# Attended sums of 14 of 64 units moved from TensorE and VectorE to DMAs, GpSimd and ScalarE

## What was changed

The last unit of each of the first 14 superblocks (units 3, 7, ... 55) no longer goes through `spread_attn` and `attended_sum`. Instead, SyncE issues eight DMAs that copy its eight rows of the f32 attention from `attn` over 64 partitions each, behind the load of unit 4j + 12; GpSimd multiplies the 128 x 800 elements with `kept` in one instruction; ScalarE sums the four pairs with four activations, one behind the ReLUs of each of units 4j + 8 to 4j + 11. The waits on the sums are counted anew.

```diff
@@ -40,6 +40,11 @@
 GAP_WARMUPS = 2
 COPIES = 3
 TILE_ROWS = 8
+
+OTHER = tuple(SB_START[j] + SB_UNITS - 1 for j in range(SUPERBLOCKS - 3))
+OTHER_SUMS = {SB_START[j] + 2 * SB_UNITS + c: (j, c) for j in range(len(OTHER)) for c in range(UNIT_PAIRS)}
+OTHER_ROWS = 2 * (SB_UNITS - 1)
+BROADCAST_AFTER = {min(SB_START[j] + DELAY + LOAD_SLOTS - 1, UNITS - 1): j for j in range(len(OTHER))}
 
 FREE_AT = UNITS - DELAY
 
@@ -107,6 +112,9 @@
         attn = sb("attn", [128, SEQ])
         rest = sb("rest", [128, SEQ])
         parts = sb("parts", [128, 2, SEQ], BF16)
+        spread_attn_sb = sb("spread_attn_sb", [128, UNIT_PAIRS, SEQ])
+        product_sb = sb("product_sb", [128, UNIT_PAIRS, SEQ])
+        act_scratch = sb("act_scratch", [128, SEQ])
         hist_sum = sb("hist_sum", [128, HALF])
         attended = sb("attended", [128, HALF])
         bias_columns = sb("bias_columns", [128, HALF])
@@ -135,6 +143,9 @@
         def superblock(unit):
             j = sum(start <= unit for start in SB_START) - 1
             return j, unit - SB_START[j]
+
+        def spread_before(unit):
+            return unit - sum(other < unit for other in OTHER)
 
         def attn_banks(unit):
             return key_ps if unit > FREE_AT and (unit - FREE_AT) % 2 == 1 else attn_ps
@@ -175,6 +186,10 @@
         inv_ready = sem("inv_ready")
         split_steps = sem("split_steps")
         parts_ready = sem("parts_ready")
+        attn_made = sem("attn_made")
+        attn_broadcast = sem("attn_broadcast")
+        product_made = sem("product_made")
+        product_summed = sem("product_summed")
         attn_spread = sem("attn_spread")
         attn_summed = sem("attn_summed")
         bn_steps = sem("bn_steps")
@@ -209,12 +224,23 @@
                 sp.dma_start(history[:, slot, :, :, :].rearrange("f h p s -> f (h p s)"),
                              hist_dram[unit, :, :]).then_inc(batch_landed[slot], 16)
 
+            def broadcast(j):
+                sp.wait_ge(attn_made, j + 1)
+                wait(sp, product_made, j)
+                for c in range(UNIT_PAIRS):
+                    for h in range(2):
+                        row = 32 * c + OTHER_ROWS + h
+                        sp.dma_start(spread_attn_sb[64 * h:64 * h + 64, c, :],
+                                     attn[row:row + 1, :].unsqueeze(1).to_broadcast([1, 64, SEQ])).then_inc(attn_broadcast, 16)
+
             hist_quads = hist_dram[0, :, :].rearrange("f (h p s) -> f h p s", h=2, p=4)
             sp.dma_start(history[:, 0, :, 0:2, :], hist_quads[:, :, 0:2, :]).then_inc(first_quad_landed, 16)
             sp.dma_start(history[:, 0, :, 2:4, :], hist_quads[:, :, 2:4, :]).then_inc(batch_landed[0], 16)
             sp.dma_start(candT[:, :, :, :].rearrange("f h g v -> f (h g v)"), cand_dram).then_inc(cand_landed, 16)
             for unit in range(1, UNITS):
                 load(unit)
+                if unit in BROADCAST_AFTER:
+                    broadcast(BROADCAST_AFTER[unit])
                 if unit == LOAD_SLOTS - 1:
                     sp.dma_start(params[:, EARLY:PARAMS], params_dram[:, EARLY:PARAMS]).then_inc(late_landed, 16)
             sp.wait_ge(result_ready, 2)
@@ -258,23 +284,37 @@
 
             def split(j):
                 bank = j % 2
-                done = 4 * j
+                done = 3 * j
                 pool.wait_ge(inv_ready, j + 1)
                 wait(pool, parts_ready, j)
+
+                wait(pool, attn_broadcast, 16 * 2 * UNIT_PAIRS * min(j, len(OTHER)))
                 pool.tensor_scalar(attn[:, :], weights[:, bank, :], inv_sum[:, bank:bank + 1], 1.0,
-                                   ALU.mult, ALU.mult).then_inc(split_steps, 1)
+                                   ALU.mult, ALU.mult).then_inc(attn_made, 1)
                 pool.tensor_scalar(part_a[:, :], weights[:, bank, :], inv_sum[:, bank:bank + 1], param("keep1"),
                                    ALU.mult, ALU.mult).then_inc(split_steps, 1)
+                pool.wait_ge(attn_made, j + 1)
+                pool.wait_ge(split_steps, done + 1)
+                pool.tensor_tensor(rest[:, :], attn[:, :], part_a[:, :], ALU.subtract).then_inc(split_steps, 1)
                 pool.wait_ge(split_steps, done + 2)
-                pool.tensor_tensor(rest[:, :], attn[:, :], part_a[:, :], ALU.subtract).then_inc(split_steps, 1)
-                pool.wait_ge(split_steps, done + 3)
                 pool.tensor_scalar(part_b[:, :], rest[:, :], param("keep2"), 1.0,
                                    ALU.mult, ALU.mult).then_inc(split_steps, 1)
-                pool.wait_ge(split_steps, done + 4)
+                pool.wait_ge(split_steps, done + 3)
 
                 if j >= 2:
-                    pool.wait_ge(attn_spread, SB_START[j - 1])
+                    pool.wait_ge(attn_spread, spread_before(SB_START[j - 1]))
                 pool.tensor_tensor(parts[:, bank, :], rest[:, :], part_b[:, :], ALU.subtract).then_inc(parts_ready, 1)
+
+            def multiply(j):
+                first = 2 * OTHER[j] % KEPT_SLOTS
+                pool.wait_ge(attn_broadcast, 16 * 2 * UNIT_PAIRS * (j + 1))
+                pool.wait_ge(masked_summed, UNIT_PAIRS * (OTHER[j] + 1))
+
+                wait(pool, product_summed, UNIT_PAIRS * j)
+                pool.tensor_tensor(product_sb[:, :, :].rearrange("p c s -> p (c s)"),
+                                   spread_attn_sb[:, :, :].rearrange("p c s -> p (c s)"),
+                                   kept[:, first:first + 2, :, :].rearrange("p g v s -> p (g v s)"),
+                                   ALU.mult).then_inc(product_made, 1)
 
             def constants():
                 pool.wait_ge(late_landed, 16)
@@ -305,6 +345,8 @@
                     mask(j + 2)
                 if j == 1:
                     constants()
+                if j < len(OTHER):
+                    multiply(j)
 
         @block.scalar
         def _(act):
@@ -318,6 +360,13 @@
                     for v in range(2):
                         act.activation(hidden[:, g % HID_SLOTS, v, :], banks[:, v, at * SEQ:(at + 1) * SEQ], ACT.Relu,
                                        bias=query[:, 2 * g + v:2 * g + v + 1]).then_inc(relu_done, 1)
+
+            def product_sum(j, c):
+                col = UNIT_PAIRS * OTHER[j] + c
+                act.wait_ge(product_made, j + 1)
+                wait(act, product_summed, UNIT_PAIRS * j + c)
+                act.activation(act_scratch[:, :], product_sb[:, c, :], ACT.Copy,
+                               accum_out=attended[:, col:col + 1]).then_inc(product_summed, 1)
 
             def exponent(j):
                 bank = j % 2
@@ -361,6 +410,8 @@
                 if unit + 1 in SCORED_IN:
                     exponent(SCORED_IN[unit + 1])
                 relu(unit)
+                if unit in OTHER_SUMS:
+                    product_sum(*OTHER_SUMS[unit])
                 if unit == UNITS - 2:
                     exponent(LAST - 1)
 
@@ -447,7 +498,7 @@
                 if unit == FREE_AT + 1:
                     pe.wait_ge(relu_done, 4 * (UNITS - 1))
                 else:
-                    wait(pe, attn_summed, UNIT_PAIRS * (unit - 1 if unit > FREE_AT else unit))
+                    wait(pe, attn_summed, UNIT_PAIRS * spread_before(unit - 1 if unit > FREE_AT else unit))
                 banks = attn_banks(unit)
                 for v in range(2):
                     for at in range(2):
@@ -474,7 +525,8 @@
                         pe.matmul(z1[:, h, pairs], w1[rows, 2, :], average[rows, pairs],
                                   start=False, stop=False, skip_group_check=True)
                 if stage == 1:
-                    pe.wait_ge(attn_summed, pairs.stop)
+                    pe.wait_ge(attn_summed, UNIT_PAIRS * spread_before(pairs.stop // UNIT_PAIRS))
+                    pe.wait_ge(product_summed, UNIT_PAIRS * len(OTHER))
                     for h in range(2):
                         rows = slice(64 * h, 64 * h + 64)
                         product = pe.matmul(z1[:, h, pairs], w1[rows, 0, :], attended[rows, pairs],
@@ -521,7 +573,8 @@
                     if unit == DELAY:
                         pe.wait_ge(spread_made, 1)
                         pe.wait_ge(query_ready, 1)
-                    spread_attn(unit - DELAY)
+                    if unit - DELAY not in OTHER:
+                        spread_attn(unit - DELAY)
                 if unit >= 1:
                     keys(unit - 1)
 
@@ -552,7 +605,12 @@
             def masked_sum(g):
                 dve.wait_ge(hist_ready, g + 1)
 
-                wait(dve, attn_summed, 2 * (g - KEPT_SLOTS + 1))
+                if g >= KEPT_SLOTS:
+                    unit, at = divmod(g - KEPT_SLOTS, 2)
+                    if unit in OTHER:
+                        dve.wait_ge(product_made, OTHER.index(unit) + 1)
+                    else:
+                        dve.wait_ge(attn_summed, UNIT_PAIRS * spread_before(unit) + 2 * at + 2)
                 for u in range(2):
```

(9 more changed lines are left out.)

## What the kernel has to compute

```python
cand = candidate_features @ Wi + bi                 # 512 x 64
hist = history_features @ Wi + bi                   # 512 x 200 x 64
hidden = relu((cand @ Wq)[:, None, :] + hist @ Wk)
scores = where(seq < history_length[:, None], hidden @ Wv, -1e9)
attn = softmax(scores, axis=1)                      # 512 x 200
interest = einsum('bs,bse->be', attn, hist)         # the attended sum
avg = sum(hist * mask, axis=1) / history_length
x = concatenate([interest, cand, avg], axis=1)      # 192
x = relu(_bn(x @ W1 + b1)); x = relu(_bn(x @ W2 + b2)); x = relu(_bn(x @ W3 + b3))
y = sigmoid(x @ Wo + bo)
```

## Baseline

| | |
|---|---|
| measured time, median of 3 runs | 211.29 us (210.03 to 211.59) |
| profiled execution, first to last instruction (span; the only time that the profile gives of it) | 207.3 us |
| PE busy | 199.0 us, 96% of the span |
| DVE busy | 175.0 us, 84% |
| ACT busy | 105.7 us, 51% |
| POOL busy | 69.1 us, 33% |
| packets of the queue that loads the history | 71.6% of the time of 16 DMA engines |
| chain that ended last | PE 94%; of the span: hist_ps L411 46%, key_ps L426 22%, score_ps L438 12%, attn_ps L456 8% |
| mean granted TensorE clock | 0.992 of full speed |

### Profiler output for the unedited kernel

One profiled execution on the slowest core, in us unless ns is written; L12 is line 12 of the kernel. 1 busy time (PEld: TensorE's weight loads), 2 busy tenths in 40 slices (PEclk: granted clock), 3 DMA queues, 4 the chain that ended last, 5 costly groups with the idle time before them and its releaser, 6 DMA issues.

```text
span 207.3 us, 6381 instructions
## 1 busy us (share of the span) xinstructions
PE 199.0 (96%) x2124; PEld 76.1 (37%) x2124; DVE 175.0 (84%) x1083; ACT 105.7 (51%) x304; POOL 69.1 (33%) x124
## 2 busy tenths in 40 slices
PE   7999999999999999999999999999999999999763
PEld 3422333343433434343434334333434334343431
DVE  1458588989899898989899898989898998999970
ACT  2245355535465455555365553555454654546733
POOL 7910331816060422406060513315060604224710
PEclk9999999999999999999999999999999999999996
DMA  6999999797969798897979797987969795000000
GB/s 178 412 426 410 414 421 408 261 352 237 323 228 332 246 313 293 260 348 236 317 255 328 219 335 256 309 315 245 340 227 322 234 345 209 0 2 3 3 0 0
DMA packets 10225, 53.72 MB, mean 259 GB/s; under 512 B 1105, under 2 KB 2001, under 8 KB 10194
## 3 DMA queue, kind: packets, MB, share of 16 engines
q1 hardware_dynamic: 9906, 52.95, 71.6%
q10 hardware_dynamic: 288, 0.37, 0.6%
HBM read 53.32 MB, written 0.00 MB: 257 GB/s over the span
## 4 chain that ended last, share of the span: by engine, by line
PE 94%; ACT 2%; DVE 2%; issue 1%; ACTq 0%; DVEq 0%
PE hist_ps L411 46%; PE key_ps L426 22%; PE score_ps L438 12%; PE attn_ps L456 8%; PE score_ps L381 2%; ACT hidden L319 1%; DVE scratch L571 1%; PE hist_ps L469 1%; PE score_ps L487 1%; PE score_ps L495 1%; ACT x L335 1%; PE hist_ps L480 1%; ACT result L347 0%; DVE kept L558 0%; PE key_ps L456 0%
## 5 line engine op out<-in xcount | busy, mean ns | idle before, releaser
L319 ACT ACTIVATE hidden<-key_ps,query 128x200 f32<-128x200 f32 x252 | 87.1, 428 | 54.0 <-PE key_ps L426 53.8
L558 DVE SCALAR_TENSOR_TENSOR kept<-item,lens,hist_ps 128x200 f32<-128x200 f32 x256 | 92.7, 416 | 9.7 <-PE hist_ps L411 9.7
L411 PE MATMUL hist_ps<-history,params 128*64 128x400 f32 x512 | 100.3, 512 | 0.1
L571 DVE CUSTOM_DVE_ANT_0 scratch<-attn_ps,kept 128x200 f32<-128x200 f32 x244 | 75.2, 358 | 0.2 <-PE attn_ps L456 0.2
L426 PE MATMUL key_ps<-kept,params 64*64 64x400 f32 x504 | 54.8, 506 | 0.5 <-DVE kept L558 0.2
L411 PEld LDWEIGHTS hist_ps<-history,params 128*64 128x64 f32 x512 | 31.0, 136 | 64.4 <-issue 62.5
L264 POOL TENSOR_SCALAR attn<-weights,inv_sum 128x200 f32<-128x200 f32 x17 | 7.4, 435 | 121.3 <-DVE inv_sum L586 121.3
L438 PE MATMUL score_ps<-hidden,wv_rows 128*32 128x200 f32 x512 | 25.2, 336 | 1.3 <-ACT hidden L319 1.2
L327 ACT ACTIVATE weights<-scores,neg_max 128x200 f32<-128x200 f32 x17 | 7.9, 462 | 33.0 <-DVE neg_max L580 33.0
L456 PE MATMUL attn_ps<-parts,spread 64*64 64x200 bf16 x488 | 22.3, 258 | 0.0
L438 PEld LDWEIGHTS score_ps<-hidden,wv_rows 128*32 128x32 f32 x512 | 15.0, 109 | 16.1 <-ACT hidden L319 11.1
(11 more groups left out here) (67 smaller groups left out, 55.8 us busy)
## 6 DMA issues: line engine op xcount, KB each, us to landing
history<-history_dram SPq DMA_DIRECT2D x63, 800.0 KB, 5.2
history<-history_dram SPq DMA_DIRECT2D x2, 400.0 KB, 4.7
candT<-candidates_dram SPq DMA_DIRECT2D x1, 256.0 KB, 5.5
params<-parameters_dram SPq DMA_DIRECT2D x1, 248.5 KB, 12.4
params<-parameters_dram ACTq DMA_DIRECT2D x1, 226.5 KB, 2.6
lens_raw<-lengths_dram ACTq DMA_DIRECT2D x1, 136.5 KB, 3.7
probability<-result SPq DMA_DIRECT2D x1, 2.0 KB
```

Of the source, the lines that this page charges most:

```text
L319: act.activation(hidden[:, g % HID_SLOTS, v, :], banks[:, v, at * SEQ:(at + 1) * SEQ], ACT.Relu, bias=query[:, 2 * g + v:2 * g + v + 1]).t ...
L411: product = pe.matmul(hist_ps[64 * h:64 * h + 64, g % 2, 0:QCOLS], param("wi"), history[:, slot, h, 2 * at:2 * at + 2, :].rearrange("f p s ...
L558: dve.scalar_tensor_tensor(out=kept[:, g % KEPT_SLOTS, u, :], in0=item[:, :], scalar=pair_len[:, col:col + 1], in1=hist_ps[:, g % 2, u * S ...
L571: dve.tensor_tensor_reduce(scratch[:, at, v, :], banks[:, at, v * SEQ:(v + 1) * SEQ], kept[:, q % KEPT_SLOTS, v, :], 1.0, 0.0, ALU.mult, A ...
```

## On the chip

New time over old: 1.466, so slower.

| | before | after |
|---|---|---|
| measured time, median | 211.2 us | 311.2 us (306.7 to 312.3) |
| ratio after to before | | 1.466, 95% interval 1.456 to 1.476 |
| span of the profiled execution | 207.3 us | 310.5 us |
| PE busy | 199.0 us, 96% | 228.2 us, 73% |
| packets of the history's queue, share of 16 engines | 71.6% | 77.6% |

Two of the four runs after (311.46 and 312.28 us) count as slow, over 1.5% above the fastest: the ratio is of fast runs alone, while the page and the timelines are of the run of 312.28 us.

The account below looks back on a forecast made before the run. TensorE, busy for 96% of the span, was taken as the bound; 14 dropped spreadings at 0.17 us save 2.4 us, with the added work off the path if in time, giving 209.0 us, range 207.2 to 215.0 us.

Parts of the forecast that it names:

- the landing of the eight copies: Eight small copies, queued behind the load issued at 105.57 us, were expected to land at about 113 us.
- strongest way to the other side: Broadcasts some 2 us later delay GpSimd's next split; TensorE loses about 0.6 us per superblock: 217.3 us; slower by over 1%: 0.27.
- The saving on TensorE: On TensorE's chain, dropping 14 spreadings saves 0.17 us a unit (0.13 to 0.30 us), 2.4 us in all.
- clip the saving: ScalarE's ReLUs before the keys end at 107.98 us, where the spreading started, 107.97 us, and may limit the saving.
- VectorE's relief: VectorE, 84% busy, is not waited for, so the sums it loses buy nothing by themselves.
- the load ahead of the copies: The load ahead of the broadcasts goes out at 105.57 us and takes about 5.3 us.
- The sums fit into ScalarE's idle time: ScalarE's added sums, first at about 117 us, fit into the 1.10 us it waits in a unit.
- the multiply took 1.87 us, less than the 2.3 us counted: GpSimd's multiply of 800 columns takes 2.3 us, done at 115.3 us, before the next split near 116.1 us.

## Afterwards

### Why the prediction was wrong

The prediction was 209.0 us with a range to 215.0 us; the change took 311.2 us.

- **The main cause: copying one row to 64 partitions is slow, and it was taken to be fast.** The step that failed is the landing of the eight copies. The prediction had the last one land some 7.4 us after the load ahead of them went out: 5.3 us for that load, and about 2 us for the copies. In the trace 16.05 us passed from the first issue to the multiply that waits for the copies: 4.15 us behind history, and then 11.45 us for the copies' own packets. All packets of a copy read the same partition, and the 8 x 51.2 KB = 410 KB of a superblock needed 11.1 to 11.8 us of the queue, 35 to 37 GB/s. With the same copies reading 64 rows on 64 partitions, and bytes, packets, order and waits as they were, these 410 KB took 2.9 to 4.6 us, the multiply started 7.56 us after the first issue, about what the prediction had counted, and the kernel took 212.0 us. With the copies left out it took 211.1 us. So neither the number of DMAs, nor small packets, nor GpSimd, nor ScalarE made the loss.
- The Trainium skill ("SBUF — State Buffer", Door 1: The DMA port swizzle) says that DMA bandwidth depends on how many of 16 ports the partitions reach, and that partitions 0 to 3 together, one port, gave 27.6 GB/s at 1 MiB. The eight rows of this change lie on partitions 6, 7, 38, 39 and 70, 71, 102, 103, by that page on two ports. The trace agrees in kind: its 35 to 37 GB/s for one partition at a time are above the page's figure for one port and below twice that figure, 55 GB/s by estimate, for two. Whether it is the port or the partition that limits, the runs leave open.
- **How this became 100 us, part one: the queue.** From one burst of copies to the next passed 18.6 us on average, where a superblock had taken 11.5 us; 14 times the difference is about 100 us, the whole loss. History comes through the same queue. With the same slow copies going out and no engine but their issuer waiting for them, the kernel took 276.7 us, 66 us more than with no copies, and 48% of its chain was waiting for history. Four loads of 800 KB need 7.7 us at the 426 GB/s seen in the trace, an estimate; with 2.9 to 4.6 us of copies from many partitions they about fit into 11.5 us, with the 9.6 to 11.1 us of copies from one partition they don't. The prediction put the copies behind the history and left out what they cost the history behind them.
- **Part two: a ring of waits.** The remaining 311.2 - 276.7 = 35 us is what the waiting for the copies adds. GpSimd runs in order: multiply, then the split of the next superblock, whose result the next copies need. Copy 16.05 us, multiply 1.87 us and attention 0.43 us close a ring of 18.36 us, against 11.5 us for a superblock before. With each multiply put behind the next split, and double buffers, the kernel took 286.3 us, and TensorE then waited 54.2 us for history instead of 72.1 us for the attention parts. The two parts are no independent shares: 4.15 us of the ring are themselves time behind history in the queue, and the kernels of 276.7 and 286.3 us ran once each. The prediction named this mechanism as its strongest way to the other side, but priced it as a delay of 2 us and 217.3 us in all.
- **The saving on TensorE was nil.** The prediction took 0.17 us a unit, 2.4 us in all, for the missing spreading. It noted that the ReLUs end just where the spreading starts and may clip the saving, and still counted it; that term measured nothing. The keys start 0.15 us behind the last ReLU, so a round of TensorE lasted 2.51 us with the spreading and 2.51 us without. With one of the four ReLUs left out in those 14 units the round was 2.33 us and the kernel took 208.2 us (ratio 0.990, 0.985 to 0.994). The spreading had filled a wait: with the copies left out and everything else kept, the change gave nothing (ratio 1.0005, 0.997 to 1.004).
- **What held:** VectorE's relief bought nothing (busy 160.2 us instead of 175.0 us with the copies left out, at the same time). The 5.3 us that the prediction gave the load ahead of the copies agrees with the 5.2 us (median) that a load took to land before, but by luck: the row that it was read from is the issuing of three loads. The sums fit into ScalarE's idle time, and the multiply took 1.87 us, less than the 2.3 us counted.
- **The clock was no cause of its own in the superblock looked at.** TensorE's granted clock was 0.50 (1.2 GHz) from 123 to 125 us, after a wait of over 4 us, and the eight matmuls of a projection took 2.48 us instead of 1.56. But TensorE still waited for GpSimd in the same superblock: 5.18 us before the spreading at 140.45 us. The slow matmuls used up waiting time. For the other superblocks this isn't shown.

### What to carry to other kernels

Before copying a row over partitions by DMA, ask how many partitions the copy reads, not how many bytes it moves: one source partition gave 35 to 49 GB/s here, 16 or more gave over 85 GB/s, and such copies in the queue of the main loads delay the loads even if nobody waits for them. Before counting on time from a busy engine's removed work, look for the next wait of the instruction behind it, with the gap from signal to start added: here an engine 96% busy had none to give until a ReLU went as well. And where an engine works in order, add up the ring through it (copy, multiply, next producer) and compare it with the period.

### What the runs showed that was not expected

- The median packet of 800 bytes within SBUF took longer than the median one of 6400 bytes from HBM when every copy read one partition: 296 ns against 244 ns; from 16 or 64 partitions it took 38 and 41 ns. But the median misleads: with copies that nobody waited for it was 117 ns, still from one partition, and a superblock's copies took 9.6 to 11.1 us all the same.
- While such copies ran, the DMA engines' busy share was 69 to 81% from 125 to 133 us for 28 to 49 GB/s: the share of busy time said nothing of what moved.
- SyncE needed 10.70 us to issue eight DMAs into a queue of slow copies, and 4.96 us when the packets were fast. The four loads of history behind such copies went out at 130.43 us, only when the eight issues that began at 119.69 us were done.
- GpSimd multiplied 800 columns in 1.87 us, where 200 columns took 0.57 us: 2.3 ns a column instead of 2.8 ns.
